# Attention block: result copies moved from ScalarE to VectorE, with a new order of transposes, batch jobs and score maxima

### What is the reference?

```python
x = x + tanh(g_xattn) * (attn(layernorm(x), ctx))      # attn, per head:
#   y  = softmax(causal(q @ k.T) * scale) @ v          # type 0
#   y += softmax((qc @ kc.T) * scale) @ vc             # type 1
#   return y @ Wp + bp
x = x + tanh(g_ffn) * ffn(layernorm(x))
#   w = top-2 of sigmoid(x @ Wg), normalized
#   (silu(x@Ws1)*(x@Ws3))@Ws2 + sum_e w_e*(silu(x@We1_e)*(x@We3_e))@We2_e, over 3
```

### What was edited?

VectorE instead of ScalarE copies the results of both types out of their bank, in steps 1 and 5. In a step TensorE transposes a result before the value products and no longer at the step's end, and transposes the maxima in step 0 instead of 1. The jobs of the sequence before move from units 0 to 2 to units 0, 1 and 3 on TensorE (1 and 2 on VectorE), some in halves. The score tiles for the maxima come in another order: two masked query tiles of type 0 (384 and 512 keys) first, then the four of type 1, then the two narrow ones. On VectorE the normalization and the copy come before the maxima of their step.

```diff
+        A_ORDER = [(0, 2), (0, 3), (1, 0), (1, 1), (1, 2), (1, 3), (0, 1), (0, 0)]
         def a_unit(k):
-            y, r = (1, k) if k < 8 else (0, k - 8)
-            qt, pair = (r // 2 if y else QT - 1 - r // 2), r % 2
-            return y, qt, pair, (SEQ if y else P * (qt + 1))
-        JOBS = [("max", 0), ("prev", "y"), ("prev", "yt0"), ("prev", "yt1"), ("prev", "z0"), ("y", 0, 1), ("prev", "z1"),
-                ("max", 1), ("y", 0, 0), ("y", 1, 1),
-                ("max", 2), ("y", 1, 0), ("prev", "rt0"), ("prev", "rt1"), ("prev", "logits"), ("y", 2, 1),
-                ("max", 3), ("y", 2, 0), ("y", 3, 1)]
+            y, qt = A_ORDER[k // 2]
+            return y, qt, k % 2, (SEQ if y else P * (qt + 1))
+        JOBS = [("max", 0), ("prev", "y"), ("prev", "yt0"), ("prev", "yt1"), ("y", 0, 1),
+                ("max", 1), ("y", 0, 0), ("prev", "z0"), ("prev", "z1"), ("y", 1, 1),
+                ("max", 2), ("y", 1, 0), ("y", 2, 1),
+                ("max", 3), ("y", 2, 0), ("prev", "rt0"), ("prev", "rt1"), ("y", 3, 1), ("prev", "logits")]
...
# ScalarE
-                        if v == 1 and g > 0:
-                            exponentials(b, g, v, lambda: copy_o(b, g - 1, 0))
-                        elif v == 1 and not first:
-                            exponentials(b, g, v, lambda: copy_o(b - 1, G - 1, 0))
-                        elif v == 5:
-                            exponentials(b, g, v, lambda: copy_o(b, g, 1))
-                        else:
-                            exponentials(b, g, v)
-                        if v == 1 and not (last and g == G - 1):
+                        exponentials(b, g, v)
+                        if v == 0 and not (last and g == G - 1):
                             high_rows(b, G * b + g + 1, (g + 1) % 2, "max", g)
-                        if not first and v in (3, 4) and g in (0, 2):
+                        if not first and v in (3, 4) and g in (0, 3):
                             columns_out(b, ("yt" if g == 0 else "rt") + str(v - 3))
-                        if not first and (g, v) == (2, 5):
+                        if not first and (g, v) == (3, 7):
                             router_exp(b)
...
# VectorE
+            def copy_o(b, g, y):
+                u = G * b + g
+                dve.wait_ge(av_done, AV0 + 8 * u + (4 if y else 8))
...
+                if g:
+                    dve.wait_ge(misc_ready, MR0 + job(b, "y", g - 1, y) + 1)
+                elif not (isinstance(b, int) and b == 0):
+                    dve.wait_ge(misc_ready, MR0 + (job(b - 1, "y", G - 1, 1) if y else job(b, "prev", "y")) + 1)
+                dve.tensor_copy(osb[:, y], ps[:, O_BANK]).then_inc(o_copied, 1)
...
-                        if not (last and g >= 2):
-                            unit_max(G * b + g + 2, g % 2, 2 * v)
-                            unit_max(G * b + g + 2, g % 2, 2 * v + 1)
-                        if v == 1 and not (last and g == G - 1):
-                            middle_rows(G * b + g + 1, (g + 1) % 2)
                         if v == 2 and g > 0:
                             normalize(G * b + g - 1, 0, job(b, "y", g - 1, 0))
                         elif v == 2 and not first:
                             normalize(G * b - 1, 0, job(b, "prev", "y"))
+                        if v == 1 and (g or not first):
+                            copy_o(b if g else b - 1, (g - 1) % G, 0)
+                        if v == 5:
+                            copy_o(b, g, 1)
                         if v == 6:
                             normalize(G * b + g, 1, job(b, "y", g, 1))
-                        if not first and g == 0 and v in (5, 7):
-                            residual(b, (v - 5) // 2)
-                        if not first and (g, v) == (1, 3):
-                            second_stats(b)
-                        if not first and g == 2 and v < 2:
-                            second_rows(b, v)
+                        if not first and g == 1 and v in (3, 4):
+                            residual(b, v - 3)
+                        if not (last and g >= 2):
+                            unit_max(G * b + g + 2, g % 2, 2 * v)
+                            unit_max(G * b + g + 2, g % 2, 2 * v + 1)
+                        if v == 0 and not (last and g == G - 1):
+                            middle_rows(G * b + g + 1, (g + 1) % 2)
+                        if not first and g == 1 and v in (3, 7):
+                            second_stats(b, v // 7)
+                        if not first and g == 2 and v in (3, 4, 7):
+                            second_rows(b, {3: (0,), 4: (1,), 7: (2, 3)}[v])
...
# TensorE
                         key_scores(b, g, v, 1)
+                        if v == 2 and g > 0:
+                            o_to_rows(G * b + g - 1, 0, job(b, "y", g - 1, 0))
+                        elif v == 2 and not first:
+                            o_to_rows(G * b - 1, 0, job(b, "prev", "y"))
+                        if v == 6:
+                            o_to_rows(G * b + g, 1, job(b, "y", g, 1))
                         if v >= 2:
                             times_values(b, g, v - 2)
...
                         key_scores(b, g, v, 3)
+                        if v == 0 and not (last and g == G - 1):
+                            max_to_rows(G * b + g + 1, (g + 1) % 2, job(b, "max", g))
+                        if not first and g == 0:
+                            if v in (3, 4):
+                                y_to_columns(b, v - 3)
+                        if not first and g == 1 and v in (3, 4):
+                            project_out(b, v - 3)
+                        if not first and g == 3:
+                            if v in (3, 4):
+                                normed_to_columns(b, v - 3)
+                            if v == 7:
+                                router(b)
                         if not (last and g >= 2):
                             score_unit(G * b + g + 2, ahead_b, ahead_g, 2 * v, (1,))
                             score_unit(G * b + g + 2, ahead_b, ahead_g, 2 * v + 1, (0,))
-                        if v == 1 and not (last and g == G - 1):
-                            max_to_rows(G * b + g + 1, (g + 1) % 2, job(b, "max", g))
-                        if v == 2 and g > 0:
-                            o_to_rows(G * b + g - 1, 0, job(b, "y", g - 1, 0))
-                        elif v == 2 and not first:
-                            o_to_rows(G * b - 1, 0, job(b, "prev", "y"))
-                        if v == 6:
-                            o_to_rows(G * b + g, 1, job(b, "y", g, 1))
-                        if not first and g == 0:
-                            if v in (3, 4):
-                                y_to_columns(b, v - 3)
-                            if v in (5, 7):
-                                project_out(b, (v - 5) // 2)
-                        if not first and g == 2:
-                            if v in (3, 4):
-                                normed_to_columns(b, v - 3)
-                            if v == 5:
-                                router(b)
```

More of the change, by code:

```diff
@@ L520, in _ @@
             act.dma_start(wproj[:, 1], w_proj[:, 1]).then_inc(proj_in[1], 16)
-            for s, n in ((exp_done, EXP0), (o_copied, OC0), (xT_ready, XT0)):
+            for s, n in ((exp_done, EXP0), (xT_ready, XT0)):
                 act.sem_inc(s, n)
@@ L577, in _, with exponentials @@
             act.activation(tanh_g[:], gates_g, ACT.Tanh).then_inc(tanh_ready, 1)
-            def exponentials(b, g, v, before_last=None):
+            def exponentials(b, g, v):
                 y, j, q0 = key_tile(v)
@@ L585, in exponentials @@
                 for h in range(G):
-                    if h == G - 1 and before_last:
-                        before_last()
                     act.wait_ge(b_scores, 4 * step + h + 1)
@@ L590, in exponentials @@
                                    scale=SCALE).then_inc(exp_done, 1)
[L592 to L604, removed]
             def columns_out(b, name):
@@ L644, in _ @@
             attention_batch(BATCH - 1, False, True)
-            copy_o(BATCH - 1, G - 1, 0)
             def shared_tanh(i):
@@ L720, in _ @@
             dve.memset(minus_half[:], -0.5).then_inc(rstd_const, 1)
-            for s, n in ((a_maxed, AMAX0), (misc_free, MISC0), (hid_ready, HID0), (yout_ready, YO0)):
+            for s, n in ((o_copied, OC0), (a_maxed, AMAX0), (misc_free, MISC0), (hid_ready, HID0), (yout_ready, YO0)):
                 dve.sem_inc(s, n)
@@ L783, in middle_rows @@
                 dve.sem_inc(misc_free, 1)
+            def copy_o(b, g, y):
+                u = G * b + g
+                dve.wait_ge(av_done, AV0 + 8 * u + (4 if y else 8))
+                if isinstance(u, int) and (u, y) == (0, 1):
+                    dve.wait_ge(split_low, NSPLIT * BATCH)
+                    for r in range(SPLIT_RING):
+                        dve.wait_ge(parts_out[r], parts_written(NSPLIT * BATCH, r))
+                if g:
```

(20 more changed lines are left out.)

### What did one profiled run look like?

One profiled execution on the slowest core, in us unless ns is written; L12 is line 12 of the kernel. 1 busy time (PEld: TensorE's weight loads), 2 busy tenths in 40 slices (PEclk: granted clock), 3 DMA queues, 4 the chain that ended last, 5 costly groups with the idle time before them and its releaser, 6 DMA issues.

```text
span 790.1 us, 14121 instructions
## 1 busy us (share of the span) xinstructions
PE 756.9 (96%) x4819; PEld 462.7 (59%) x4820; DVE 452.4 (57%) x678; ACT 412.4 (52%) x832; POOL 236.4 (30%) x277
## 2 busy tenths in 40 slices
PE   8999989999999999999999989999999999999992
PEld 3555434333433435334353435655999999999992
DVE  3559787777788676887768115833443333433330
ACT  2553377776666675776756872111344444344430
POOL 3875341311122121221113221276023232232322
PEclk9999999999999999999999999999999999999997
DMA  5986672234432234441330017296233332323321
GB/s 166 274 249 167 184 212 81 76 101 102 109 94 56 69 91 110 102 100 44 79 92 3 10 56 265 62 345 200 62 47 48 52 47 47 47 47 48 49 44 20
DMA packets 60192, 80.08 MB, mean 101 GB/s; under 512 B 8816, under 2 KB 47472, under 8 KB 60144
## 3 DMA queue, kind: packets, MB, share of 16 engines
q1 hardware_dynamic: 52560, 69.58, 31.8%
q0 software_dynamic: 7152, 9.34, 7.4%
q10 hardware_dynamic: 432, 0.53, 0.2%
HBM read 49.86 MB, written 29.56 MB: 101 GB/s over the span
## 4 chain that ended last, share of the span: by engine, by line
PE 79%; DVE 12%; issue 3%; ACT 2%; POOL 1%; DMA 1%; DVEq 0%; POOLq 0%; ACTq 0%
PE ps L1436 18%; PE ps L1298 11%; PE ps L1282 10%; DVE maxes L774 9%; PE ps L1444 8%; PE ps L1263 7%; PE ps L1456 7%; PE ps L1237 4%; PE ps L1465 4%; PE ps L1336 2%; PE ps L1312 2%; PE ps L1266 1%; PE ps L1425 1%; ACT arena L589 1%; PE ps L1187 1%
## 5 line engine op out<-in xcount | busy, mean ns | idle before, releaser
L774 DVE TENSOR_REDUCE maxes<-ps 128x2 f32<-128x1024 f32 (+3 forms) x256 | 252.7, 1022 | 76.6 <-PE ps L1266 41.0
L589 ACT ACTIVATE arena<-ps 128x512 f32<-128x512 f32 (+3 forms) x512 | 239.7, 519 | 94.3 <-PE ps L1282 90.9
L1282 PE MATMUL ps<-arena 98*128 98x512 bf16 (+3 forms) x512 | 168.7, 343 | 4.2 <-ACT arena L589 3.4
L1263 PE MATMUL ps<-arena 96*128 96x512 bf16 (+3 forms) x512 | 156.2, 340 | 7.2 <-DVE maxes L774 7.0
L1436 PEld LDWEIGHTS ps<-arena,V 128*128 128x128 f32 x1248 | 145.2, 192 | 1.9
L1436 PE MATMUL ps<-arena,V 128*128 128x128 f32 x1248 | 145.5, 275 | 0.0
L1282 PEld LDWEIGHTS ps<-arena 98*128 98x128 bf16 x512 | 48.5, 97 | 139.7 <-ACT arena L589 122.2
L1298 PE MATMUL ps<-arena 128*32 128x512 f32 (+3 forms) x1024 | 115.9, 524 | 2.6 <-issue 1.2
L1167 POOL DMA_INDIRECT out<-arena x39 | 60.6, 1553 | 171.9 <-ACT arena L686 169.0
L937 DVE SCALAR_TENSOR_TENSOR arena<-arena,ps 128x512 f32<-128x512 f32 x39 | 26.8, 688 | 108.2 <-ACT arena L680 108.2
L1113 POOL TENSOR_SCALAR_AFFINE_SELECT arena<-arena 128x512 f32<-128x512 f32 x64 | 40.6, 634 | 135.0 <-ACT arena L589 134.5
(11 more groups left out here) (147 smaller groups left out, 729.3 us busy)
## 6 DMA issues: line engine op xcount, KB each, us to landing
stacks<-arena SPq DMA_DIRECT2D x32, 384.0 KB, 3.1
arena<-stacks SPq DMA_DIRECT2D x64, 192.0 KB, 3.5
arena<-in_We SPq DMA_DIRECT2D x24, 512.0 KB, 7.7
arena<-stacks SPq DMA_DIRECT2D x64, 128.0 KB, 3.4
arena<-routed_rows SPq DMA_DIRECT2D x39, 129.0 KB, 2.1
arena<-stacks SPq DMA_DIRECT2D x64, 64.0 KB, 3.6
routed_rows<-pad SPq DMA_DIRECT2D x9, 387.0 KB, 4.5
out<-arena SPq DMA_DIRECT2D x16, 128.0 KB, 3.1
```

The lines of the kernel that those rows point to most:

```text
L589: act.activation(prob[:, v % 4, h, q0:SEQ], ps[:, b_bank(b, g, h)[0], q0:SEQ], ACT.Exp, scale=SCALE).then_inc(exp_done, 1)
L774: dve.tensor_reduce(maxes[:, r, y, 2 * pair:2 * pair + 2, qt], ps[:, slot:slot + 2, 0:keys], AX, ALU.max).then_inc(a_maxed, 1)
L1263: mm = pe.matmul(ps[:, slot + s, 0:keys], stk[0:ROWS, g, 2 * y, h, P * qt:P * qt + P], stk[0:ROWS, g, 2 * y + 1, h, 0:keys], start=True, s ...
L1282: pe.matmul(ps[:, bank, q0:SEQ], stk[0:STACKED, g, 2 * y + 1, h, P * j:P * j + P], stk[0:STACKED, g, 2 * y, h, q0:SEQ], start=True, stop=T ...
```

### What were the times without the change?

| | before |
|---|---|
| time, median of 3 runs | 793.38 us (790.93 to 793.97) |
| profiled execution: its time, its span | 791.86 us, 790.1 us |
| TensorE (PE) busy, of the span | 756.9 us, 96% |
| VectorE (DVE) busy | 452.4 us, 57% |
| ScalarE (ACT) busy | 412.4 us, 52% |
| GpSimd (POOL) busy | 236.4 us, 30% |
| 280 to 300 us: PE, DVE, ACT busy | 19.49, 15.42, 13.98 us |
| 440 to 470 us: PE, DVE, ACT busy | 27.79, 3.10, 25.37 us |
| granted TensorE clock | 0.993 |

### What happened to the run time?

Change in run time: -1.4%.

The changed kernel takes 781.61 us (median of 4 runs, 780.45 to 781.97), the kernel before 792.68 us on the same chips: a ratio of 0.9862, with a 95% interval of 0.9848 to 0.9876, or 11 us less. The forecast was 786 us, with 775 to 797 us as its range. Executions of the kernel before fall into two groups: of 22 timed with the first experiments, twelve at a mean granted clock of 0.992 to 0.994 took 791.2 to 792.3 us and ten at 0.989 to 0.991 took 794.1 to 795.8 us, while all four of the kernel after had 0.993 or 0.994. So some 1 us of the 11 is probably clock: the two profiled spans, at 0.993 and 0.994, differ by 9.9 us (790.1 and 780.2).

A forecast was written before the change was run, and what follows sets the result against it. TensorE was taken to set the pace in attention, with VectorE close behind. The terms +3 - 6.6 - 2 - 1.5 gave about 7 us less: 786 us, range 775 to 797.

The forecast's parts named there:

- 3 us lost in the first fourteen units: Attention units with maxima: VectorE takes two copies a unit from ScalarE, some 3 us lost over fourteen units.
- 6.6 us won by the batch jobs: Batch jobs moved beside the projection or into short step 7: about 2.2 us saved in each of three batches.
- 2 us won in the last two units: Last two units, VectorE without maxima: four copies off ScalarE, 2.3 us, count almost whole; 2 in the sum.
- 1.5 us won by the transposes: Transposes ahead of value products: no work removed, shared bank freed sooner; given 1 to 2 us, 1.5 in the sum.
- the largest engine of each step, added up: Attention unit of eight steps: each step's slowest engine, summed, gives 20.9 us before and 21.1 after.
- VectorE's excess over TensorE in a job's step: Steps with statistics and normalized rows, VectorE already slower: up to 2 us and 1.2 us lost per batch.
- The other side: Most of fourteen units: VectorE, at 97% of TensorE's load, loses 1.17 us of copy whole; 800 us; slower given 0.18.

The follow-up runs named there:

- the first experiments: Follow-up runs on the changed kernel, beginning with its two copies a unit put back on ScalarE (790.69 us, ratio 0.9972 to the kernel before).

### Why was the forecast right in its total and wrong in its terms?

The forecast was 7 us less, at 786 us; measured were 11 us less, at 781.6 us. Its sum had four terms: 3 us lost in the first fourteen units because VectorE takes the copies on, 6.6 us won by the batch jobs, 2 us won in the last two units, and 1.5 us won by the transposes.

**The main cause: ScalarE no longer makes its copies ahead of exponentials that TensorE waits for.** A unit is four heads of one sequence, in eight steps. In the kernel before, ScalarE made two copies in it, each ahead of the last exponential of its step. In step 5 the chain leaves TensorE for 1.4 us: the end of one exponential, the copy of 0.58 us and an exponential of 0.40 us, until TensorE gets a free score bank. With the two copies put back on ScalarE, and all else as changed, the kernel took 790.7 us (ratio 0.9972 to the kernel before, against 0.9862 with the change): 1.10 of the 1.38 per cent are gone, and ScalarE holds 15.7% of the chain in the middle of attention. A unit without batch jobs went from 21.48 to 22.10 us; before it was 22.01.

**The copies moved alone are not enough.** They shorten such a unit by 0.46 us, from 22.01 to 21.55, but the kernel only by 0.36%: 3.5 us (788.2 against 791.8) in the executions with full clock (a mean granted clock of 0.993 or more), less in the six of nine that lost some of it. VectorE is the next engine that TensorE waits for. With its added work the batch jobs in their old places cost 9.6 us a round (one sequence's jobs, over four units) against 7.7 before. The new order of score maxima (0.6% when undone, 786.3 us) and the new places of the batch jobs (0.6% as well, 786.4 us) are what lets VectorE carry the copies. So the parts' single worths overlap: what the copies bring depends on the other two, and no split of the 11 us among them is unique.

**The step that failed: the largest engine of each step, added up.** This gave 20.9 us a unit before and 21.1 after, a loss of 3 us over fourteen units. Measured were 22.01 and 21.48, a gain of 6.9 us over thirteen. The sum missed 1.1 us of a unit before and 0.4 after. In step 5 of the kernel before ScalarE's work was about 2.6 us (four exponentials of 0.495, a copy of 0.58) and TensorE's about as much (2.7 us of chain, read where only the copies were moved), so the sum saw no loss. But TensorE makes its score tiles through a ring of two banks: ScalarE got the third tile at 165.78 us, needed one exponential, the copy and another exponential, and TensorE had its bank only at 167.20. The copy did not wait for the value products, which had ended at 165.48; it took its turn in the queue. That its place ahead of the exponential matters, and not ScalarE's load alone, is read from this chain and not shown by a run. On the other side the sum was fair: VectorE does pay for the copy, 0.69 us each (the forecast took ScalarE's 0.58), in a stretch of 7.3 us of steps 4 to 7 in which VectorE alone holds the chain.

**The batch jobs: right direction, mis-sized.** The forecast had their new places save 2.2 us a round. The two traces give 7.7 us a round before and 7.2 after, so three rounds bring 1.2 us or so in place of 6.6. It took VectorE's excess over TensorE in a job's step for lost in full; why only a small part of it was lost is not shown. Against a kernel that has the copies on VectorE already, the places are worth 1.0 us a round and 2.3 us in the last two units.

**The last two units: right.** Forecast 2 us, measured 2.7 (34.63 to 31.92). With the copies back on ScalarE, 2.4 us of them were lost again, close to four copies of 0.58 us; in four places TensorE waited for these copies, 2.3 us in all, at the transposes that the change had moved ahead of the value products, so this move has a part in the loss. But the job places count there as well: with the old ones, 2.3 us were lost.

**The transposes ahead of the value products: unclear, as a term.** Put late again in the changed kernel, a unit without batch jobs took 0.29 us more. Added to the copies in the old order of scores, they made such a unit 0.36 us longer (21.55 to 21.91; this step moved the transposes of the maxima and the order on VectorE too), and the kernel 3 us slower at full clock (791.25 against 788.2). Their sign depends on what VectorE has to do at that moment. The whole kernel with late transposes took 793.4 us, but in it the router waits for the late normalization and the granted clock then falls to 0.57 (an estimated 1.7 us in each of two rounds), so that time doesn't price them.

**Why the total came near all the same.** An error of about 10 us in the plain units (+3 forecast, -6.9 measured) was offset by some 5 us too much for the batch jobs. That two wrong terms cancelled to within 5 us was luck. The other side, a time of 800 us if VectorE loses the copies whole, didn't come about: with the new order of score maxima VectorE took on two copies a unit and the unit still got shorter, from 22.01 to 21.48 us.

### What carries over to other kernels?

Before an engine's load is weighed, look at what stands behind an instruction in its queue: here a copy of 0.58 us on an engine that was busy for 52% of the time stood ahead of an exponential that TensorE needed for its next bank. It cost no more than its length: moving two such copies shortened a unit by 0.46 us, and putting them back lengthened it by 0.62. When such an instruction is moved to an engine that is nearly as loaded as the bottleneck, rearrange that engine's other work in the same change; here the move alone brought 0.36% and the whole 1.38%. Where a kernel repeats a unit many times, measure one unit between two marks of an idle engine: lengths that repeat within 0.03 us settle questions that the medians of whole runs leave open. And look at the granted clock of each execution before two medians are compared: 3 us of clock hid much of what the copies alone brought.

### What did the runs show of the hardware?

TensorE's granted clock fell behind stretches in which it waited for part of the time. In the profiled run of the kernel that had only its copies moved, at the passage from the projections to attention (stretch, PE busy, PEld, DVE, ACT, POOL busy, granted clock, DMA share, GB/s):

```profile
104.00:108.00 4.00, 2.65 (x13) 1.20 (x12) 3.07 (x4) 3.55 (x8) 2.97 (x4) 1.00 0.58 197
108.00:112.00 4.00, 2.29 (x9) 0.61 (x8) 4.00 (x5) 2.57 (x5) 2.59 (x4) 0.91 0.94 243
112.00:116.00 4.00, 4.00 (x14) 0.79 (x13) 2.19 (x3) 1.46 (x3) 0.00 (x0) 0.50 1.06 219
116.00:120.00 4.00, 4.00 (x18) 1.22 (x17) 2.36 (x2) 2.28 (x4) 0.00 (x0) 0.74 1.01 310
```

The kernel before, two of the same stretches:

```profile
108.00:112.00 4.00, 3.51 (x18) 1.19 (x20) 3.85 (x4) 3.58 (x9) 2.93 (x4) 1.00 0.86 236
112.00:116.00 4.00, 4.00 (x27) 1.02 (x20) 3.24 (x4) 2.68 (x6) 0.00 (x0) 1.00 1.03 234
```

TensorE was busy for 2.65 and then 2.29 of 4 us, and was granted half its clock afterwards, the lower of the two levels (1.2 and 2.4 GHz); the matmuls of that stretch took twice as long in the chain. In the kernel before it was busy for 3.51 us of the second stretch and kept the full clock. In the timeline TensorE's longest idle time there is 1.35 us. With the wait and the clock together the mark of unit 0 came 3.65 us later (131.27 and 127.62 us), more than the 3.1 us that the copies won from there to the last mark. Only this execution has a trace; that the five others with a mean clock of 0.989 to 0.991 lost it in the same place isn't shown. Full busy shares of TensorE in the low stretch (4.00 of 4.00) are no sign of speed.

What TensorE waited for there was in part one small instruction of VectorE's. By line, in the kernel with the copies alone (duration in ns min/median/max, first and last start, form):

```profile
L850 DVE TENSOR_SCALAR tbp<-row_sb,tanh_g x1: 3056/3056/3056, 106.3 to 106.3; 128x256 f32<-128x256 f32 x1
```

and in the kernel before:

```profile
L856 DVE TENSOR_SCALAR tbp<-row_sb,tanh_g x1: 1309/1309/1309, 106.5 to 106.5; 128x256 f32<-128x256 f32 x1
```

The same instruction, between operands in SBUF, took 3.06 us in one and 1.31 us in the other. GpSimd was running beside it in both; in the slow case the end, at 109.34 us, comes just after that of a GpSimd memset, at 109.18 us; in the fast one the end, at 107.82 us, just after that of a GpSimd tensor_tensor, at 107.67 us. The Trainium skill, in "SBUF — State Buffer", section "SBUF: two separate sides", says that VectorE in a mode with two ports and GpSimd take turns on a port pair, each for a whole instruction. The rows fit this, but no run here isolated it. The changed kernel had the slow form too (3.06 us) and kept its clock of 1.00 over 100 to 120 us, so the long instruction alone doesn't bring the clock down.
